# ScalarE instead of VectorE normalises the even chunks in the first part of the feed-forward block

### What is the reference?

```python
xn = _layernorm(x)                            # (x - mean) / sqrt(var + eps), no affine
a  = entmax15(layernorm_noaffine(xn @ proj))  # 16 logits a token, sorted
g1 = a @ C1
h  = (([xn, 1] @ Win1) * g1) @ Wout1.T
h  = gelu(h)
g2 = a @ C2
x  = x + 0.5 * ((([h, 1] @ Win2) * g2) @ Wout2.T)
```

### What was edited?

ScalarE computes the even chunks of `xn` as `rstd * x + (-mean * rstd)`, one activation a tile with a scale and a bias per token. VectorE computes the bias `nmr = -mean * rstd` for all tokens once in each block. ScalarE does chunk 0 ahead of everything else of the part, and chunk c+2 after its two copies of the logits of chunk c (c = 0, 2, 4), ahead of its copy of `u`. GpSimd keeps the odd chunks.

```diff
 ScalarE, ffn(s):
+                def normal(c):
+
+                    act.wait_ge(sem("xt_done", s), free(C0 + c))
+                    for t in range(CT):
+                        n = CT * c + t
+                        last = nc.scalar.activation(xn[:, 0, t, :], X[:, n, :], ACT.Identity, scale=rstd[:, n:n + 1], bias=nmr[:, n:n + 1])
+                    last.then_inc(sem("xn_even", s), 1)
+
                 def first(c, par, ahead=True):
                     if ahead:
                         to_xt(c + 1, 1 - par)
...
                     nc.scalar.activation(lg[:, CT * c:CT * c + CT, :], logits, ACT.Copy)
                     nc.scalar.activation(e1[:, CT * c:CT * c + CT, :], logits, ACT.Copy, scale=-1.0).then_inc(sem("lg_copied", s), 1)
+                    if c % 2 == 0 and c + 2 < CHUNKS:
+                        normal(c + 2)
                     act.wait_ge(sem("u_done", s), after(C0 + c))
                     nc.scalar.activation(big_a[:, bass.ds(CHUNK * c, CHUNK)], bank(4 + par)[:, :], ACT.Identity,
                                          bias=wt["b1"][:, :]).then_inc(sem("u_copied", s), 1)
 
+                act.wait_ge(sem("nmr_ready", s), REP[s] + 1)
+                normal(0)
                 to_xt(0, 0)
 VectorE, ffn(s):
                 norm(s)
 
-                def normal(c):
-
-                    dve.wait_ge(sem("norm_ready", s), REP[s] + 1)
-                    dve.wait_ge(sem("xt_done", s), free(C0 + c))
-                    for t in range(CT):
-                        n = CT * c + t
-                        last = v.tensor_scalar(xn[:, 0, t, :], X[:, n, :], mean[:, n:n + 1], rstd[:, n:n + 1], ALU.subtract, ALU.mult)
-                    last.then_inc(sem("xn_even", s), 1)
+                dve.wait_ge(sem("norm_ready", s), REP[s] + 1)
+                v.scalar_tensor_tensor(nmr[:, :], mean[:, :], -1.0, rstd[:, :], ALU.mult, ALU.mult).then_inc(sem("nmr_ready", s), 1)
...
-                normal(0)
                 for c in range(CHUNKS):
-                    if c % 2 == 0 and c + 2 < CHUNKS:
-                        normal(c + 2)
                     sort(c)
```

### What does the profiler show before the change?

How to read it: one execution, slowest core, us unless ns; L and a number is a source line. 1 busy time by engine, 2 the same in 40 slices (tenths; PEclk the granted TensorE clock), 3 DMA queues, 4 the chain that set the end, 5 groups by cost and what they waited for, 6 DMA issues and landing times.

```text
span 1109.7 us, 15297 instructions
## 1 busy us (share of the span) xinstructions
PE 941.4 (85%) x5062; PEld 743.9 (67%) x5062; DVE 758.0 (68%) x2113; ACT 490.5 (44%) x1060; POOL 336.9 (30%) x358
## 2 busy tenths in 40 slices
PE   2738764737889999999999996979999989999997
PEld 1526532525679999866667665769999966667665
DVE  5576749576868998866467615768989866637633
ACT  2426573426534555543434334625555543343331
POOL 1525550325556666500000001226666510000000
PEclk9968876868979999989999997989999989999999
DMA  6000000000000000042123220000000023223221
GB/s 213 1 0 1 1 1 1 1 0 1 0 1 1 1 1 1 1 128 83 69 88 97 76 68 10 1 1 1 1 1 1 1 79 107 78 77 133 88 84 51
DMA packets 27438, 43.06 MB, mean 39 GB/s; under 512 B 5088, under 2 KB 9184, under 8 KB 27104
## 3 DMA queue, kind: packets, MB, share of 16 engines
q1 hardware_dynamic: 27360, 42.09, 11.9%
HBM read 39.45 MB, written 2.62 MB: 38 GB/s over the span
## 4 chain that ended last, share of the span: by engine, by line
PE 72%; DVE 13%; issue 7%; ACT 5%; DMA 1%; POOL 1%; SPq 0%; DVEq 0%; ACTq 0%
PE PS L740 22%; PE PS L858 11%; PE PS L831 11%; PE PS L795 3%; PE PS L819 3%; PE PS L820 3%; PE PS L635 2%; PE PS L722 2%; PE PS L665 2%; PE PS L586 1%; DVE xn L1361 1%; PE PS L591 1%; PE PS L840 1%; PE PS L650 1%; DVE acc L1606 1%
## 5 line engine op out<-in xcount | busy, mean ns | idle before, releaser
L1132 ACT ACTIVATE prod<-PS,gate_s 128x192 f32<-128x192 f32 x384 | 140.5, 418 | 124.9 <-PE PS L740 120.4
L1606 DVE SCALAR_TENSOR_TENSOR acc<-PS,gate_s,acc 128x192 f32<-128x192 f32 x512 | 187.8, 405 | 7.2 <-PE PS L740 5.5
L740 PE MATMUL PS<-wqkv_h,xt_h 128*128 128x384 f32 x512 | 181.4, 354 | 2.0 <-ACT prod L1132 1.9
L740 PE MATMUL PS<-wqkv_h,xt_l 128*128 128x384 f32 x512 | 174.1, 340 | 0.0
L740 PE MATMUL PS<-wqkv_l,xt_h 128*128 128x384 f32 x512 | 174.0, 340 | 0.0
L1173 ACT ACTIVATE p_t<-PS 128x512 f32<-128x512 f32 (+3 forms) x160 | 83.7, 531 | 186.1 <-PE PS L822 116.3
L858 PEld LDWEIGHTS PS<-late,mx_s 128*128 128x128 f32 x1024 | 132.6, 196 | 36.0 <-issue 29.5
L858 PE MATMUL PS<-late,mx_s 128*128 128x128 f32 x1024 | 138.8, 282 | 7.7 <-DVE X L1682 6.4
L831 PE MATMUL PS<-p_t,qkv 128*65 128x512 f32 (+3 forms) x320 | 143.1, 533 | 0.0
L1642 DVE TENSOR_REDUCE row_max<-PS 128x1 f32<-128x512 f32 (+3 forms) x160 | 93.8, 608 | 58.2 <-PE PS L795 42.6
L740 PEld LDWEIGHTS PS<-wqkv_h,xt_h 128*128 128x128 f32 x512 | 97.3, 190 | 11.7 <-DVE acc L1606 3.7
(11 more groups left out here) (241 smaller groups left out, 1683.6 us busy)
## 6 DMA issues: line engine op xcount, KB each, us to landing
mx_s<-spread SPq DMA_DIRECT2D x256, 128.0 KB, 2.9
out_dram<-X SPq DMA_DIRECT2D x8, 256.0 KB, 2.3
raw<-wqkv_dram SPq DMA_DIRECT2D x1, 1536.0 KB, 6.8
late<-late_dram SPq DMA_DIRECT2D x1, 1024.5 KB, 8.8
early<-early_dram SPq DMA_DIRECT2D x1, 745.5 KB, 4.2
spread<-rw_t SPq DMA_DIRECT2D x16, 32.0 KB, 1.6
raw<-split_dram SPq DMA_DIRECT2D x1, 384.0 KB, 7.7
w_gx<-w_in_dram SPq DMA_DIRECT2D x8, 1.0 KB, 2.5
```

Source lines behind the costliest of these rows:

```text
L740: last = nc.tensor.matmul(bank(4 + g % RING)[:, 0:2 * QKV], x_part[:, par, tok], w_part[:, cols], start=(m == 0), stop=(m == 2))
L1132: nc.scalar.activation(prod[:, t % 2, 2 * m + h, :], bank(4 + g % RING)[:, h * QKV:(h + 1) * QKV], ACT.Copy, scale=gate_s[:, par, t, e:e + ...
L1606: last = v.scalar_tensor_tensor(acc[:, q, h, :], y, weight, acc[:, q, h, :], ALU.mult, ALU.add)
```

### How long did it take before?

| | |
|---|---|
| time, median of 3 | 1110.51 us (1109.79 to 1111.07) |
| profiled execution | 1111.58 us, span 1109.7 us, mean granted TensorE clock 0.924 of full speed |
| busy share of the span | TensorE 85%, VectorE 68%, ScalarE 44%, GpSimd 30% |
| chain that ended last | TensorE 72%, VectorE 13%, issue 7%, ScalarE 5% |
| first part, s=0 | from 18.8 us (first `xn`) to 50.7 us (last sort) |
| first part, s=2 | from 194.5 us to 221.8 us |

### Did it help?

Run time stayed within half a per cent, up by 0.32%.

The changed kernel takes 1113.10 us (median of 20 executions, 1106.97 to 1123.51) against 1110.63 us before (20 executions, 1108.67 to 1113.97). The ratio is 1.0032, 95% interval 1.0016 to 1.0047: slower by 0.3%, and above the range of the prediction. (The ratios in this text are those on record, taken over all executions; they are not quotients of medians, and that of the two medians is 1.0022 here.) The spread is as telling as the median: it grew from 5.3 to 16.5 us.

A forecast was written before the change was run, and what follows sets the result against it. It took TensorE's passage through the eight chunks, which VectorE's sorting and entmax await, to bound each feed-forward block's start. Second block 0.9 - 0.5 + 0.6, about 1.0 us, first block 0: 1110.5 - 1.0 = 1109.5 us, range 1107.6 to 1111.4.

The forecast's parts named there:

- The first quartet on ScalarE takes 1.64 us and chunk 0 is ready 0.9 us sooner: Start of each feed-forward block: four ScalarE pieces take 1.64 us instead of VectorE's 2.79, chunk 0 ready about 0.9 us sooner.
- The transposes of chunk 2 lose 0.5 us, since their weight load is exposed: Second block, chunk 2: quartet queued behind chunk 0's logits copies ends near 202.9, exposing the weight load; loss 0.5 us.
- Chunk 6 gains 0.6 us, chunk 4 is even: Second block: chunk 6's quartet ends near 214.5, so its transposes start 0.6 us sooner; chunk 4 neither gains nor loses.
- The first block gains nothing, as two quartets lose 0.5 us each and VectorE's cast waits for GpSimd's split: First block: early gain gone by chunk 4; chunk 6's 0.6 us hidden behind GpSimd's weight split, to 51.80; counted 0.
- Sum 1.0 us of gain, at the clock of the trace before: Whole kernel: second block gains 0.9 - 0.5 + 0.6, about 1.0 us, first block 0; 1110.5 becomes 1109.5 us.
- A rise one chunk later, 2 us in one block: Rival: ScalarE delays TensorE, its clock rises one chunk later, near 2 us in one block, 1111.5 us; slower had 0.10.

### Why was the prediction wrong?

The prediction was no measurable change: 1109.5 us, between 1107.6 and 1111.4. The kernel became slower, 1110.63 to 1113.10 us, ratio 1.0032 (1.0016 to 1.0047).

**The main cause.** ScalarE's quartets (the four activations that normalise one even chunk) of chunks 2, 4 and 6, queued behind the logits' copies, keep the operand of TensorE's transposes back to the moment when TensorE wants it or later. With these quartets computed one chunk sooner, still on ScalarE, the kernel took 1106.02 us, 6.7 us less than the 1112.72 us of the changed kernel beside it and 0.3% less than before. So neither ScalarE's slower arithmetic nor anything in the later stages is to blame, but the place of the quartets in ScalarE's queue. Moving those of chunks 4 and 6 alone gave 1107.03 us, that of chunk 2 alone 1109.87 us, beside 1110.77 us of the kernel before. With only chunk 0 on ScalarE, and chunks 2, 4 and 6 left on VectorE, it took 1110.90 us beside 1110.06 (ratio 1.0003, 0.9988 to 1.0019), so the loss is with the later quartets as far as 12 executions tell. Not run was the kernel before with VectorE's own quartets a chunk earlier: whether the gain over the kernel before needs ScalarE at all is not shown.

**How so short delays cost so much.** "The part" is here the time from `rstd` to the first operation of entmax. The waits themselves are 1.00 us for each of chunks 4 and 6 at TensorE's upper clock, and about 0.27 us a chunk at the lower. At most, with the upper clock at chunks 4 and 6 in both blocks, that is 2 x (1.00 + 1.00 + 0.27) = 4.5 us, and before there were waits of 0.88 and 1.63 us in the same places, so waits alone would have made the change a small gain. What can cost more is the clock: a chunk takes 2.19 us at 2.4 GHz and 4.27 at 1.2, and a rise that comes one chunk later costs some 2.1 us. The first trace of the changed kernel (1111.85 us) has the rise of the second block 11.5 us behind the first transposes, where before it came after 7.1 us; the part took 28.64 us instead of 27.77, though its waits were shorter. (In the first block it was the other way round: the rise came after some 11 us instead of 15, and the part took 33.26 us instead of 35.00.) The other (1119.49 us) has no rise until the last chunk: 28.8 us at granted clock 0.50, the part 35.07 us, and 6.4 of the 7.6 us between the two executions. Of 32 executions of the changed kernel 10 lie above 1114.73 us, the longest of the kernel before; their mean is 1118.2 us, that of the other 22 is 1111.7. With all quartets moved ahead none of 12 lies above 1112.62. The executions also fall into a quick group and a long one: 4 of 32 of the changed kernel lie at 1106.97 to 1108.09 us and the next at 1110.65; with chunk 2 moved 6 of 12 lie at 1106.73 to 1107.62 and the next at 1112.13; with all moved 8 of 12 at 1104.31 to 1106.92 and the next at 1110.07. Between the quick groups of the changed kernel and of all moved lie about 2 us (means 1107.5 and 1105.4), so much of the 6.7 us is that quick executions have become common.

That the delays themselves put off the rise is not shown. In the sixteen parts of the eight traces the clock rose 7 to 20 us behind the first transposes in the kernels that do not delay chunk 2, and 11 to 29 us in those that do; the ranges overlap. With all quartets moved ahead, in an execution of 1110.07 us, it rose 19 to 20 us behind them in the first block, although no transposes waited.

The Trainium skill ("TensorE: Matmul & The Clock Gate", Part 1) calls the lower clock the default, which activity releases, and warns that the same kernel can see the change at different points from run to run. The two traces of one program agree: 11.5 us and about 29 us behind the first transposes.

The steps of the prediction, one by one:

- *The first quartet on ScalarE takes 1.64 us and chunk 0 is ready 0.9 us sooner.* Right in the trace: 1.65 us and 0.19 us for the product; from the start of the norm's last step to the first transposes 2.31 us instead of 3.24. In the time it didn't show: with this step alone the kernel took 1110.90 us beside 1110.06, with an interval that leaves room for a gain of 1.3 us at most.
- *The transposes of chunk 2 lose 0.5 us, since their weight load is exposed.* Too much: from the first transposes to those of chunk 2 it was 5.38 us and became 5.64, a loss of 0.26.
- *Chunk 6 gains 0.6 us, chunk 4 is even.* Right: the idle time went from 1.63 to 1.00 us and from 0.88 to 1.00.
- *The first block gains nothing, as two quartets lose 0.5 us each and VectorE's cast waits for GpSimd's split.* Chunk 2 lost 0.25 us there, and chunk 4 was reached at the upper clock. The wait of the cast is real (the cast took 3.55 us instead of 1.38), but the split isn't fixed in time: it follows the odd chunks, began at 43.32 instead of 45.13, and entmax began at 51.56 instead of 53.38. How much of these 1.8 us is the clock, which in the trace before rose later and fell once, isn't separated.
- *Sum 1.0 us of gain, at the clock of the trace before.* This is the step that failed. It counted the later quartets as waits alone, and took the clock of one execution of the kernel before as given, though the change acts on the two stretches in which the clock rises. In place of a gain of 1.0 us the medians show a loss of 2.5 us, and taking the same quartets out of their place gives back 6.7 us, where the waits are 4.5 us at most. A rise one chunk later, 2 us in one block, was named as the strongest way to the other side, with 0.10 for slower. The traces fit that way in part: the rise of the second block came 4.4 us later in one execution of the changed kernel and some 22 us later, with a part 7.3 us longer than before, in the other. That the delay causes it is not shown, and in the first block the rise came sooner.

Left open: whether a delay of about 0.27 us an even chunk at the low clock, in a stretch that the records show as busy almost throughout, puts the rise off, and how. The runs show that moving the quartets brings the time back, not what the clock's control saw. Open too is the middle of the distribution: without the 10 long executions the changed kernel's mean is still about 1 us above that of before (1110.4 to 1110.8 in three sets), and one trace of each near the middle is too few to say in which part, as everything outside the two parts varied by 2.3 us from trace to trace (1046.7 to 1049.0). And the one run meant to keep the waits but not the idleness, with useless matmuls, lost the long executions (none above 1114.40 us) but not the median (1112.64 us); it shortened the idle stretches only from 1.00 to 0.57 us.

### What carries over to other kernels?

Where a short part starts with TensorE at its lower clock, the first question to a change isn't how long the moved operations take but whether TensorE's operand is ready before TensorE wants it; here operands that arrived just in time cost 6.7 us, more than the 4.5 us of their waits. Work that another engine does ahead of TensorE is worth trying a whole step earlier in that engine's queue, as soon as its buffer is free, instead of behind the copies of the step before; here that turned a loss of 0.3% into a gain of 0.3%. And a part in which the clock rises has a spread of its own: compare distributions of executions, look whether they fall into groups with the median between them, and take a second trace before believing the first.

### What did the runs show of the hardware?

- The clock rose 7 to 29 us behind the first transposes of a block, in traces of programs that differ by a few instructions or by none. For 28.8 us TensorE was at granted clock 0.50 with 28.62 us shown as busy.
- Of four idle stretches of 1.62 to 1.63 us at full clock, two were followed by a fall (transposes 0.66, then 1.06 us: the second block with only chunk 0 on ScalarE, and the first block of the kernel before), and two were not (0.66, then 0.60: the other block of each). Stretches of 1.00 us were not followed by one in the traces here.
- In the first tens of microseconds the granted clock of the profile can't be relied on: the windows view of the kernel before gives 1.00 for 18.70 to 37.00, where the transposes took 1.06 us, the time that they take elsewhere at 0.50.
